# Time-mixing levels: one two-head product of 128 rows against two products of 64 rows, heads in banks of their own

### Which function is being tuned?

```python
def step(state, inp):
    k_t, v_t, w_t, r_t = inp
    kv = k_t[..., :, None] * v_t[..., None, :]
    state = (1.0 - w_t)[..., :, None] * state + kv
    y_t = jnp.einsum('bhi,bhij->bhj', r_t, state)
    return (state, y_t)
state, ys = jax.lax.scan(step, state0, (k, v, w, r))
```

### What was edited?

Levels 2 to 5 read the receptance from the plain rows R, and make a product of 64 rows and 32 columns for each head and block of 32 tokens. The two heads alternate, and each writes to a bank of its own, in levels 6 and 7 too. R2, its zeros, the copies into and out of it, and the copies of decay totals to PSUM are gone, and so are the waits for them; the load of the expert weights no longer waits.

```diff
@@ scale_r (VectorE): levels 2 to 5 as the others, on 512 columns in SBUF
-        if 2 <= l <= SMALL:
-            if l >= 3:
-                dve.wait_ge(m.tot_ps, IN_PSUM.index(s) + 1)
-            v = m.R2[g][:].rearrange("p h (n two s) -> p h n two s", two=2, s=s)[:, :, :, 1, :]
-            t = (tot(s, g) if l == 2 else psum_tot(s, g)).rearrange("p (n two) -> p n two", two=2)[:, :, 0]
-            nc.vector.tensor_tensor(v, t.unsqueeze(1).unsqueeze(3).broadcast_to([P, NH, S // (2 * s), s]), v,
-                                    ALU.mult).then_inc(r_done, 1)
-            return
-        if l == SMALL + 1:
-            dve.wait_ge(m.r_back, NH * (g + 1))
@@ banks
-        return bank[(l * NCH + g) % 4 * 2].rearrange("p (h c q) -> p c h q", h=NH, q=QB)
+        return m.psum[:, g % 4 * 2:g % 4 * 2 + 2, 0:NC * QB].rearrange("p h (c q) -> p h c q", q=QB)
@@ mix_sync
-        sp.wait_ge(lev_ps, (SMALL + 1) * NCH)
-        sp.wait_ge(r_back, NH * NCH)
@@ mix_scalar
-        for g in range(NCH):
-            for h in range(NH):
-                other = slice((1 - h) * LD, (2 - h) * LD)
-                nc.scalar.activation(R2[g][other, h, :], m.ident1[other, 0:1].broadcast_to([LD, S]), ACT.Copy,
-                                     scale=0.0).then_inc(r2_zero, 1)
-        for g in range(NCH):
-            act.wait_ge(r_done, NCH + g + 1)
-            for h in range(NH):
-                rows = slice(h * LD, (h + 1) * LD)
-                nc.scalar.activation(R2[g][rows, h, :], group(m.R, g)[rows, :], ACT.Copy).then_inc(r2_in, 1)
-        m.show_totals(act, 4)
-        m.show_totals(act, 8)
...
-        m.show_totals(act, 16)
-        for g in range(NCH):
-            act.wait_ge(r_done, SMALL * NCH + g + 1)
-            for h in range(NH):
-                rows = slice(h * LD, (h + 1) * LD)
-                nc.scalar.activation(group(m.R, g)[rows, :], R2[g][rows, h, :], ACT.Copy).then_inc(r_back, 1)
@@ level (TensorE)
             if l <= SMALL:
                 for c in range(NC):
                     for q in range(4):
                         t = c * CH + q * QB
-                        mm = nc.tensor.matmul(both_heads(l, g)[QB * q:QB * (q + 1), c, :, :], kk[:, t:t + QB],
-                                              R2[g][:, :, t:t + QB], start=True, stop=True)
+                        for h in range(NH):
+                            ch = slice(h * LD, (h + 1) * LD)
+                            mm = nc.tensor.matmul(small_banks(g)[QB * q:QB * (q + 1), h, c, :], kk[ch, t:t + QB],
+                                                  rr[ch, t:t + QB], start=True, stop=True)
...
-            for n in range(NS):
-                h, c = divmod(n, NC)
-                ch = slice(h * LD, (h + 1) * LD)
+            for c in range(NC):
+                t = c * CH
...
-                    t = c * CH
-                    mm = nc.tensor.matmul(ps[0:2 * QB, n, :],
-                                          kk[ch, t:t + 2 * QB], rr[ch, t + 2 * QB:t + CH], start=True, stop=True)
+                    for h in range(NH):
+                        ch = slice(h * LD, (h + 1) * LD)
+                        mm = nc.tensor.matmul(ps[0:2 * QB, h * NC + c, :], kk[ch, t:t + 2 * QB],
+                                              rr[ch, t + 2 * QB:t + CH], start=True, stop=True)
```

More of the change, by code:

```diff
@@ L1222, in time_mix_scales @@
     q_done, odd_zero, r_done, k_done, tot_done = (sem(n) for n in ("q_done", "odd_zero", "r_done", "k_done", "tot_done"))
-    m.lev_ps, m.r_back = sem("lev_ps"), sem("r_back")
+    m.lev_ps = sem("lev_ps")
     m.q_done, m.odd_zero, m.r_done, m.k_done, m.tot_done = q_done, odd_zero, r_done, k_done, tot_done
-    m.tot_ps = sem("tot_ps")
-    IN_PSUM = (4, 8, 16)
     def tot(s, g):
         return group(m.D, g) if s == 1 else TOT[s][:, g, :]
[L1232 to L1251, removed]
     def zero_odd(pool, g):
@@ L1804, in time_mix_stage @@
     A = [at(f"A{g}", [P, NS, CH], F32, b + g * NS * CH * 4) for g in range(NCH)]; b += NCH * NS * CH * 4
-    R2 = [at(f"recept2_{g}", [P, NH, S], F32, m.raw_at + g * NH * S * 4) for g in range(NCH)]
-    m.R2 = R2
     AD = [at(f"AD{g}", [P, NS, QB], F32, b + g * NS * QB * 4) for g in range(NCH)]
@@ L1818, in time_mix_stage @@
     m.w_hi, m.w_lo = sem("w_hi"), sem("w_lo")
-    heads_ready, r2_zero, r2_in = sem("heads_ready"), sem("r2_zero"), sem("r2_in")
-    q_done, r_done, k_done, tot_done, lev_ps, r_back = m.q_done, m.r_done, m.k_done, m.tot_done, m.lev_ps, m.r_back
+    heads_ready = sem("heads_ready")
+    q_done, r_done, k_done, tot_done, lev_ps = m.q_done, m.r_done, m.k_done, m.tot_done, m.lev_ps
     yh = at("ty_h", [P, KC, T], F32R, m.base)
@@ L1851, in lbanks, with small_banks @@
         return m.psum[:, j:j + 2, :].rearrange("p b (n q) -> p (b n) q", q=2 * QB)
-    def both_heads(l, g):
-        return bank[(l * NCH + g) % 4 * 2].rearrange("p (h c q) -> p c h q", h=NH, q=QB)
+    def small_banks(g):
+        return m.psum[:, g % 4 * 2:g % 4 * 2 + 2, 0:NC * QB].rearrange("p h (c q) -> p h c q", q=QB)
     def mix_sync(sp):
@@ L2001, in take_level @@
                 dve.wait_ge(lev_take, k - NCH + 1)
-                nc.vector.copy_predicated(AD[g][:], masks[:, l, :].unsqueeze(1).broadcast_to([P, NS, QB]),
-                                          bank[k % 4 * 2].rearrange("p (n q) -> p n q", q=QB)).then_inc(lev_take, 1)
+                nc.vector.copy_predicated(AD[g][:].rearrange("p (h c) q -> p h c q", h=NH),
+                                          masks[:, l, :].unsqueeze(1).unsqueeze(1).broadcast_to([P, NH, NC, QB]),
+                                          small_banks(g)).then_inc(lev_take, 1)
             elif l == SMALL + 1:
@@ L2065, in level @@
             k = l * NCH + g
-            if k >= 4:
+            if l == 2:
+                pe.wait_ge(lev_take, 2 * g + 2)
+            else:
                 pe.wait_ge(lev_take, k - 3 if k < NL * NCH - 2 else k - 1)
@@ L2072, in level @@
             kk, rr, ps = group(m.K, g), group(m.R, g), lbanks(l, g)
[L2073 to L2077, removed]
             if l <= SMALL:
@@ L2081, in level @@
                         t = c * CH + q * QB
-                        mm = nc.tensor.matmul(both_heads(l, g)[QB * q:QB * (q + 1), c, :, :], kk[:, t:t + QB],
-                                              R2[g][:, :, t:t + QB], start=True, stop=True)
+                        for h in range(NH):
+                            ch = slice(h * LD, (h + 1) * LD)
+                            mm = nc.tensor.matmul(small_banks(g)[QB * q:QB * (q + 1), h, c, :], kk[ch, t:t + QB],
+                                                  rr[ch, t:t + QB], start=True, stop=True)
                 mm.then_inc(lev_ps, 1)
                 return
-            for n in range(NS):
-                h, c = divmod(n, NC)
-                ch = slice(h * LD, (h + 1) * LD)
+            for c in range(NC):
+                t = c * CH
                 if l == SMALL + 1:
                     for q in (0, 2):
-                        t = c * CH + q * QB
-                        mm = nc.tensor.matmul(ps[QB * q:QB * (q + 1), n, 0:QB], kk[ch, t:t + QB],
-                                              rr[ch, t + QB:t + 2 * QB], start=True, stop=True)
-                else:
-                    t = c * CH
-                    mm = nc.tensor.matmul(ps[0:2 * QB, n, :],
-                                          kk[ch, t:t + 2 * QB], rr[ch, t + 2 * QB:t + CH], start=True, stop=True)
+                        for h in range(NH):
+                            ch = slice(h * LD, (h + 1) * LD)
+                            mm = nc.tensor.matmul(ps[QB * q:QB * (q + 1), h * NC + c, 0:QB],
+                                                  kk[ch, t + q * QB:t + (q + 1) * QB],
+                                                  rr[ch, t + (q + 1) * QB:t + (q + 2) * QB], start=True, stop=True)
+                else:
+                    for h in range(NH):
+                        ch = slice(h * LD, (h + 1) * LD)
+                        mm = nc.tensor.matmul(ps[0:2 * QB, h * NC + c, :], kk[ch, t:t + 2 * QB],
+                                              rr[ch, t + 2 * QB:t + CH], start=True, stop=True)
             mm.then_inc(lev_ps, 1)
```

### What does the profiler show before the change?

One profiled execution on the slowest core, in us unless ns is written; L12 is line 12 of the kernel. 1 busy time (PEld: TensorE's weight loads), 2 busy tenths in 40 slices (PEclk: granted clock), 3 DMA queues, 4 the chain that ended last, 5 costly groups with the idle time before them and its releaser, 6 DMA issues. The chain is left out here.

```text
span 879.2 us, 18013 instructions
## 1 busy us (share of the span) xinstructions
PE 793.5 (90%) x6632; PEld 519.5 (59%) x6632; DVE 687.8 (78%) x1027; ACT 524.3 (60%) x959; POOL 351.7 (40%) x292
## 2 busy tenths in 40 slices
PE   3999999999999999998999999998558978999995
PEld 2863333333333333332378888887558867999884
DVE  5789899999899999995157666568997795555477
ACT  4420688888688888887854334452666634666452
POOL 5430255535554574358310000014684771444300
PEclk9985799999799999999999999999595999999998
DMA  6597022222122222200049000000005223444342
GB/s 236 186 218 273 2 46 55 54 61 57 30 52 51 55 54 56 48 16 16 14 125 204 1 1 13 1 1 23 38 5 229 81 92 77 123 125 124 122 147 72
DMA packets 59510, 69.97 MB, mean 80 GB/s; under 512 B 24768, under 2 KB 46400, under 8 KB 59040
## 3 DMA queue, kind: packets, MB, share of 16 engines
q1 hardware_dynamic: 55272, 58.30, 25.1%
q0 software_dynamic: 3408, 9.38, 3.0%
q10 hardware_dynamic: 744, 1.15, 0.4%
HBM read 40.07 MB, written 26.62 MB: 76 GB/s over the span
## 5 line engine op out<-in xcount | busy, mean ns | idle before, releaser
L680 ACT ACTIVATE probs_t<-psum 128x512 f32<-128x512 f32 x512 | 271.7, 602 | 100.6 <-PE psum L780 98.7
L694 DVE TENSOR_REDUCE row_max<-psum 128x1 f32<-128x1024 f32 x256 | 297.9, 1213 | 10.9 <-PE psum L764 10.6
L621 POOL TENSOR_TENSOR lut_sum<-lut_sum,lut_tmp 128x1080 f32<-128x1080 f32 x60 | 151.8, 2531 | 164.7 <-DVE lut_tmp L719 164.0
L764 PE MATMUL psum<-KS,QS 48*128 48x512 f32 x512 | 191.1, 477 | 18.7 <-DVE row_max L694 18.0
L780 PE MATMUL psum<-QS,KS 50*128 50x512 f32 x512 | 195.9, 474 | 1.4 <-ACT probs_t L680 1.4
L780 PEld LDWEIGHTS psum<-QS,KS 50*128 50x128 f32 x512 | 84.0, 191 | 136.7 <-ACT probs_t L680 128.6
L792 PE MATMUL psum<-probs_t,VS 128*32 128x512 f32 x1024 | 140.5, 622 | 1.0
L764 PEld LDWEIGHTS psum<-KS,QS 48*128 48x128 f32 x512 | 83.3, 202 | 74.4 <-DVE row_max L694 69.0
L2307 POOL DMA_INDIRECT y_rows<-y_slot,ids x39 | 37.3, 955 | 60.8 <-ACT y_slot L2366 60.5
L719 DVE TENSOR_SCALAR lut_tmp<-lut_idx,lut 128x1080 f32<-128x1080 int32 x60 | 48.6, 812 | 10.2 <-POOL lut_sum L621 10.2
L1177 POOL TENSOR_TENSOR rstd<-var_eps,minus_half 128x4 f32<-128x4 f32 x8 | 8.3, 1044 | 100.5 <-DVE var_eps L1172 100.5
(11 more groups left out here) (306 smaller groups left out, 1796.9 us busy)
## 6 DMA issues: line engine op xcount, KB each, us to landing
KS<-k_rows SPq DMA_DIRECT2D x31, 192.0 KB, 4.4
QS<-q_rows SPq DMA_DIRECT2D x31, 192.0 KB, 4.8
x_rows<-zero_rows SPq DMA_DIRECT2D x1, 4992.0 KB, 18.4
x_slot<-x_rows SPq DMA_DIRECT2D x39, 128.0 KB
m_raw<-experts_w SPq DMA_DIRECT2D x2, 2432.0 KB, 12.1
q_rows<-part SPq DMA_DIRECT2D x8, 512.0 KB, 8.8
y_token<-y_rows SPq DMA_DIRECT2D x8, 512.0 KB, 7.5
x_tok<-x SPq DMA_DIRECT2D x4, 512.0 KB, 7.6
```

What stands on the lines that cost most here:

```text
L621: nc.gpsimd.tensor_tensor(wsum[:, c % 2, :], wsum[:, c % 2, :], wtmp[:, slot % 2, :], ALU.add).then_inc(lut_add, 1)
L680: nc.scalar.activation(pt[:, k % NPT, :], ring(k)[:], ACT.Exp, scale=float(E) ** -0.5).then_inc(p_ready, 1)
L694: nc.vector.tensor_reduce(mx[:, n % 2, col:col + 1], m.psum[:, 2 * (k % 2):2 * (k % 2) + 2, :], AX_XY, ALU.max).then_inc(max_done, 1)
L764: mm = nc.tensor.matmul(MX[k % 2][h][:], QS[n % NQK][rows(g, NROW), st * P:(st + 1) * P], KS[n % NQK][rows(g, NROW), h * BLK:(h + 1) * BLK ...
```

### How long did it take before?

| | us |
|---|---|
| median of 3 runs (878.09 to 881.55) | 879.89 |
| profiled execution | 881.02 |
| its span | 879.2 |
| TensorE busy | 793.5 |
| VectorE busy | 687.8 |
| ScalarE busy | 524.3 |
| GpSimd busy | 351.7 |

### What was predicted before the run?

The prediction took instruction blocks, one per 128 records, to bound TensorE in this stretch, with VectorE as full. It summed 880 + 29 + 4 - 6 - 2 = 905 us, 8 in 10 between 892 and 916 us.

### Faster or slower?

The edit cost 3.2% of the run time.

| | before | after |
|---|---|---|
| median, us | 881.15 (10 runs) | 908.73 (903.97 to 913.74, 10 runs) |
| profiled execution, us | 881.02 | 906.51 |
| its span, us | 879.2 | 904.7 |

The ratio is 1.032 (95% interval 1.029 to 1.036): 27.6 us slower by the medians, 25.5 us by the two spans.

What follows compares the result with a forecast made beforehand.

Steps and rivals of the forecast that it cites:

- eight blocks at 3.6 us: Levels 2 to 5: 1,024 more records need 8 more instruction blocks of 128 records, 29 us added, all on the path.
- The rival of the prediction: Levels 2 to 5: VectorE set the 3.66 us pace; end about 870 us; 0.05 chance given to faster by over 0.5%.
- VectorE's shorter passes: Receptance passes on VectorE: halved by the change, leaving VectorE slack, with no gain in time.
- The expert weights' load beside the blocks: From the stage's start: weights load beside the instruction blocks, where a gap was 4.26 instead of 1.57 us; about 4 us added.
- Alternating heads in the last level: Last level, busy 12.6 us: heads alternating in their own banks overlap and take about half, 6 us back.
- The copies: ScalarE copies into and back from the two-head tile: removing them gives back perhaps 1 to 2 us of waits.
- The main term: Levels 2 to 5: 8 more instruction blocks at 3.6 us each, 29 us added.

### Why was the prediction right?

**The main cause.** The kernel got 27.6 us slower because it gives TensorE 1,024 more records, each a matmul and its weight load, in a stretch where TensorE waits for its instructions. They came in 16 KB packets, 62 in the whole kernel instead of 54, one for 128 records and one per 3.7 us: eight more, 30 us. Two runs settle it. With every product of levels 2 to 5 of the old kernel issued twice, and nothing else changed, it took 911.64 against 881.8 us. With the new kernel's products kept but each read as 16-bit values, so that one matmul and one weight load replace two of each, it took 879.22 us. Levels 2 to 5 took 59.8 and 60.0 us in the two kernels with 2,048 records there, and 29.7 us in both with 1,024. That the pauses are waits for a transfer fits a third observation: beside a load of 316 to 453 GB/s (616 to 630 us) they grew to 4.3 and 5.2 us, and with the load held back the second was 1.58 us. What fills the 2.4 to 2.8 us between a packet and the next run stays open. The number of products, their rows and columns, the exchanges between the engines and the clock (0.50 in one of these kernels, 1.00 in another) did not matter to the pace.

**The pace was read from where the pauses stood.** The prediction held that runs of 127 or 128 records 3.5 to 3.7 us apart, whose ends fit no product group, with 16 packets of 16 KB in the stretch, mean a block of instructions per 128 records; it forecast eight blocks at 3.6 us, 29 us. Levels 2 to 5 grew by 30.3 us, from 29.7 to 60.0. The trap was that VectorE, always busy at 1.75 us per group, had the same pace (two groups in 3.5 us). The two-column products (levels 0 and 1) told them apart. They take VectorE's products as input, but VectorE had finished the last of these at 621.01 us, and the runs at 623.29 and 627.02 us still stood 3.46 and 3.73 us after the run before (timelines of the kernel before):

```profile
619.60 1.41 DVE L1319 TENSOR_TENSOR prod<-key,recept 128x512 f32<-128x512 f32 x1
```

```profile
627.02 0.71 PE L2160 MATMUL psum<-heads,prod 128*32 128x2 f32 x39 [1.84 <-issue]
```

VectorE's pace in levels 3 to 5 of the kernel before, one pass for the receptance and one for the mask per group:

```profile
642.41 1.21 DVE L1299 TENSOR_TENSOR recept<-psum,recept 128x1024 f32<-128x1024 f32 x1
643.54 0.72 DVE L2002 COPY_PREDICATED AD<-masks,psum 128x512 f32<-128x512 int32 x1
644.16 1.21 DVE L1299 TENSOR_TENSOR recept<-psum,recept 128x1024 f32<-128x1024 f32 x1
```

The rival of the prediction, that the pace was VectorE's and the kernel would end at 870 us, is refuted by the doubled products; the 29.7 us of the kernel with 16-bit values, whose VectorE had the short passes, speak against it too.

**VectorE's shorter passes bring nothing.** Forecast so; the passes fell from 1.21 to 0.72 us, and VectorE waited 39.5 us for the level products.

**The expert weights' load beside the blocks.** Forecast at 4 us from one pause of 4.26 us. By TensorE's timeline level 2 began 3.0 us later, after pauses of 4.32 and 5.15 us. With the load held back the kernel took 902.31 us (900.91 to 909.63); its trace shows level 2 earlier by 3.9 us and 3.0 us lost again in level 6, where the load then fell.

**Alternating heads in the last level.** Forecast at 6 us back. Levels 6 and 7 became 7.8 us shorter in the trace; with the heads one after the other again the kernel took 916.29 us, 7.6 us more. At one clock (0.50) a record of the last level took 57 instead of 93 ns, so 128 records would be 4.6 us shorter (an estimate from these two); the rest is the clock, which rose to 1.00 at 703.3 us and, with the old order, had not risen at 718 us. The prediction held that the level's products would take half; at one clock they took 0.61. It left the clock out, and the clock made up for this and more, so that the 6 us came near 7.5 partly by luck.

**The copies.** Forecast at 1 to 2 us back. Level 6, which waited for them, is 0.3 us shorter, and even that need not be theirs: with the heads one after the other and the copies gone it took 8.9 us, where the kernel before took 8.1 (at a granted clock of 0.50 against 0.86, which this comparison cannot take out). This is the term that was too large: TensorE waited 1.3 us there for ScalarE, but the blocks there still started 3.58 and 3.94 us apart (runs at 656.41, 659.99 and 663.93 us), close to the pace without such waits.

**The sum.** 29 + 4 - 6 - 2 = 25 us forecast; by stages 30.3 + 3.0 - 7.5 - 0.3 = 25.5 us measured in the spans, 27.6 us in the medians. The main term was right by its mechanism; that the sum came within 1 us of the spans is in part luck, since the four terms missed by 1.0 to 1.7 us each, in both directions.

The Trainium skill (Runtime: NRT & Kernel Launch, section Instruction fetch mechanics) says that the instruction memory is refilled in blocks of 16 KiB, 256 instructions, with the next fetched while the current one runs. The packets agree: 1.02 MB in 62, and 128 records of a matmul and a weight load each. It also says that the cost of crossing a block boundary is mostly hidden. In this stretch the measurement decides otherwise: in levels 2 to 5 of the changed kernel each boundary showed 1.7 to 2.7 us of idle time, and before them, beside a large load, 4.3 and 5.2 us.

The Trainium skill (TensorE: Matmul & The Clock Gate, section Part 3: Packing small matmuls) has weight loads overlap with running matmuls only where their row groups differ. The last level agrees: with row halves alternating 57 ns a record, with the same half 93, at one clock.

### What carries over to other kernels?

Where TensorE's timeline shows runs of about 128 records that end in the middle of a group of products, each followed by idle time on "issue", the price of a product there is its share of an instruction block, whatever its rows and columns: two heads in one product padded with zeros were worth their copies, and products of half the size were not cheaper. Count the packets of the instruction queue before and after; eight more were 30 us. Once two limits have the same pace, a shorter pass on the one brings nothing while the other stays; look for work that only one of them touches to find which it is.

### What did the runs show of the hardware that was not expected?

- The pace of the blocks did not depend on the work: 3.73 us (products of 32 columns, granted clock 0.50, busy 1.60 us of it), 3.86 us (64 columns, clock 1.00, busy 2.04 us, mean of 11 runs from 641.84 to 684.33 us), 3.77 us (16-bit, clock 0.50, busy 1.3 us, mean of 6 runs). The packet itself moved in 0.2 us, 1.2 us after a run's start; the next run began 2.4 to 2.8 us after it.
- A record of 64 rows and 32 columns took 12.5 ns at a granted clock of 0.50 (128 in 1.60 us), less than one of 128 rows and 64 columns at 1.00 (16 ns, 127 in 1.99 us). So one small record is the quicker one, even at half the clock, but two of them stand where one stood, and neither mattered to the pace.
- The granted clock was 0.50 from 627 to 690 us with TensorE busy 26.1 of 63 us, and 0.90 to 1.00 over the same stretch in the kernel with doubled products, busy 37.3 of 63 us. Neither changed the pace of the levels.
